# Second attention merged into the loop over the dense experts, on four batches at once

## The diff under test

attention1 and experts1 become one function, `layer1`. While the dense experts of batches 4i to 4i+3 go through their 33 steps, the attention of the next four runs in pieces hung on step numbers, and the gathers and first normalization of the four after these. The attention of the first four runs ahead of that loop, in an iteration of its own (i = -1) without experts. Every attention operation that can now takes four batches in one instruction (512 columns) or four instructions in a row. `low` goes to GpSimd for three of four pairs of experts, the lag of the multiplications down grows from 3 to 5 steps, and `hid` has 8 buffers in place of 4. The attention has two PSUM banks. Loops in registers become loops written out. Loading and splitting `W1` moves into experts0, 208 columns with each of its 40 tiles.

```diff
+W_PART = 208
 # experts0
+            def load_weights(h, p):
+                j = 2 * h + p
+                wait_free(sp, w_split, j, 2)
+                sp.dma_start(stage[:, p, :], g.d_w1[:, ds(W_PART * j, W_PART)]).then_inc(weights_in[p], 16)
+            def weights_high(h, p):
+                j = 2 * h + p
+                act.wait_ge(weights_in[p], 16 * h + 16)
+                A.activation(g.W1_hi[:, ds(W_PART * j, W_PART)], stage[:, p, :], ACT.Copy, scale=W_SCALE).then_inc(w_high, 1)
+            def weights_low(h, p):
+                j = 2 * h + p
+                dve.wait_ge(w_high, j + 1)
+                V.scalar_tensor_tensor(g.W1_lo[:, ds(W_PART * j, W_PART)], stage[:, p, :], W_SCALE, g.W1_hi[:, ds(W_PART * j, W_PART)],
+                                       ALU.mult, ALU.subtract).then_inc(w_split, 1)
...
-def attention1(nc, g):
+def layer1(nc, g):
+        LAG = 5
+        BUF = 8
...
+        psW, psU, psO, psA, psB = g.bank[0:2], g.bank[2:5], g.bank[5], g.bank[6], g.bank[7]
...
 # GpSimd
+            def low(i, f):
+                if f % 4:
+                    pool.wait_ge(high_ready, i * NFT + f + 1)
+                    G.tensor_tensor(hid_lo[:, f % BUF, :], hid[:, f % BUF, :], hid_hi[:, f % BUF, :], ALU.subtract).then_inc(low_pool_ready, 1)
+            for k in range(8):
+                gather(0, k)
...
+            for i in range(-1, NG):
+                for f in range(NS):
+                    if i >= 0 and f >= 1:
+                        low(i, f - 1)
+                    if i + 2 < NG:
+                        if 3 <= f < 11:
+                            gather(i + 2, f - 3)
...
 # VectorE
+            def maximum(n):
+                dve.wait_ge(s_done, n + 1)
...
+                V.tensor_reduce(mx1[:, :], psB[:, 0:LOTS * NK].rearrange("p (b k) -> p b k", b=LOTS), AX, ALU.max).then_inc(mx1_steps, 1)
...
+            def sigmoid(n):
+                dve.wait_ge(en_ready, n + 1)
+                V.tensor_scalar(sig[:, :, :], en[:, :, :], 1.0, None, ALU.add).then_inc(cw_steps, 1)
+                dve.wait_ge(cw_steps, 8 * n + 1)
+                V.reciprocal(sig[:, :, :], sig[:, :, :]).then_inc(cw_steps, 1)
...
+            for i in range(-1, NG):
+                for f in range(NS):
+                    if i >= 0:
+                        if f < NFT:
+                            multiply(i, f)
+                        elif i > 0:
+                            add_x(i - 1)
+                        if f >= 1:
+                            low(i, f - 1)
+                    if i + 1 < NG:
+                        attention(i + 1, f)
+                    if i + 2 < NG:
+                        prepare(i + 2, f)
+            add_x(NG - 1)
 # TensorE
+            def attention(n, f):
+                if f == 0:
+                    turn_xn2(n)
+                if f == 1:
+                    project(n)
+                if f == 3:
+                    scores(n)
+                if f == 8:
+                    turn_p(n)
+                if f == 10:
+                    attend(n)
+                if f == 13:
+                    turn_r(n)
+                if f == 14:
+                    out_project(n)
+                if f == 21:
+                    turn_xn3(n)
+                if f == 22:
+                    affinities(n)
+                if f == 31:
+                    turn_parts(n)
+            for i in range(-1, NG):
                 for f in range(NS):
+                    if i >= 0:
+                        up(i, f)
+                        if f == NFT and i > 0:
+                            turn_sum(i - 1)
+                        if f >= LAG:
+                            down(i, f - LAG)
+                        elif i > 0:
+                            down(i - 1, NS - LAG + f)
+                    if i + 1 < NG:
+                        attention(i + 1, f)
...
-            attention1(nc, g)
-            experts1(nc, g)
+            layer1(nc, g)
```

More of the change, by code:

```diff
@@ L777, in experts0 @@
         slot_steps = sem("slot_steps")
+        stage = sb("stage", [P, 2, W_PART])
+        weights_in, w_high, w_split = [sem("weights_in_even"), sem("weights_in_odd")], sem("w_high"), sem("w_split")
         rows_in, rows_out = [sem("rows_in_even"), sem("rows_in_odd")], [sem("rows_out_even"), sem("rows_out_odd")]
@@ L1378, in experts1 @@
-        block = ctx.enter_context(nc.Block())
-        psW, psU, psO, psR = [g.bank[0], g.bank[1]], [g.bank[2], g.bank[3], g.bank[6]], g.bank[4], g.bank[5]
-        def first(i):
-            return isinstance(i, int) and i == 0
+        gathered = [sem(f"gathered_{j}") for j in range(LOTS)]
+        combined, x2_stats, x2_var, x2_rstd, xn2_ready, bo1_added = (sem("combined"), sem("x2_stats"), sem("x2_var"), sem("x2_rstd"), sem("xn2_ready"),
+                                                                     sem("bo1_added"))
@@ L1384, in _, with gate_slot, sum_slot, low_count @@
+        def gate_slot(i, f):
+            return f if i == 0 else NFT + NS * (i - 1) + f
+        def sum_slot(i):
+            return gate_slot(i + 1, NFT) if i + 1 < NG else gate_slot(i, NFT) + 1
+        def low_count(i, f):
+            per = (NFT // 4) * (1 if f % 4 == 0 else 3)
+            return i * per + (f // 4 if f % 4 == 0 else 3 * (f // 4) + f % 4 - 1) + 1
+        def wait_low(eng, i, f):
+            eng.wait_ge(low_dve_ready if f % 4 == 0 else low_pool_ready, low_count(i, f))
         @block.sync
@@ L1391, in _, with gather, x2_scale, add_bo @@
+            for i in range(NG):
+                sp.wait_ge(gate_used, sum_slot(i) + 1)
+                sp.dma_start(g.d_out[LOTS * i:LOTS * i + LOTS, :, :].rearrange("b p d -> p b d"),
                              res[:, :].rearrange("p (b d) -> p b d", b=LOTS)).then_inc(stored, 16)
             sp.wait_ge(stored, 16 * NG)
+        @block.gpsimd
+        def _(pool):
+            G = nc.gpsimd
+            def gather(n, k):
+                j, c = k // 2, k % 2
+                if n > 0 and k == 0:
+                    pool.wait_ge(combined, 8 * n)
+                G.indirect_dma_start(got[:, j, c, :], None, g.ys[:, :],
+                                     bass.IndirectOffsetOnAxis(g.slots[:, LOTS * n + j, c:c + 1], 0)).then_inc(gathered[j], 16)
+            def x2_scale(n):
+                pool.wait_ge(x2_stats, 8 * n + 8)
+                if n > 0:
+                    pool.wait_ge(xn2_ready, 4 * n)
+                G.tensor_scalar(ve2[:, :], mv2[:, :, 1], EPS, None, ALU.add).then_inc(x2_var, 1)
+                pool.wait_ge(x2_var, n + 1)
+                G.tensor_tensor(rstd2[:, :], ve2[:, :], g.mhalf[:, 0:LOTS], ALU.pow).then_inc(x2_rstd, 1)
+            def add_bo(n):
+                pool.wait_ge(xn2_ready, 4 * n + 4)
+                G.tensor_tensor(lots(g.X, n), lots(g.X, n), bcast(g.rows[:, R_BO1:R_BO1 + P].unsqueeze(1), P, LOTS, P), ALU.add).then_inc(bo1_added, 1)
+            def x3_scale(n):
+                pool.wait_ge(x3_stats, 8 * n + 8)
+                if n > 0:
+                    pool.wait_ge(xn3_ready, 4 * n)
+                G.tensor_scalar(ve3[:, :], mv3[:, :, 1], EPS, None, ALU.add).then_inc(x3_var, 1)
+                pool.wait_ge(x3_var, n + 1)
+                G.tensor_tensor(rstd3[:, :], ve3[:, :], g.mhalf[:, 0:LOTS], ALU.pow).then_inc(x3_rstd, 1)
+            def low(i, f):
[4 more added lines that the diff above has]
+                gather(0, k)
+            x2_scale(0)
+            add_bo(0)
+            for i in range(-1, NG):
[5 more added lines that the diff above has]
+                            gather(i + 2, f - 3)
+                        if f == 26:
+                            x2_scale(i + 2)
+                    if i + 1 < NG and f == 17:
+                        x3_scale(i + 1)
+                    if i + 2 < NG and f == NFT:
+                        add_bo(i + 2)
@@ new lines, in _, with xn2_copy, q_bias, k_bias @@
+        @block.scalar
+        def _(act):
+            A = nc.scalar
+            def xn2_copy(n):
+                act.wait_ge(xn2_turned, n + 1)
+                if n > 0:
+                    act.wait_ge(q_done, n)
+                A.activation(xn2T[:, :], psA[:, :], ACT.Copy).then_inc(xn2T_ready, 1)
+            def q_bias(n):
+                act.wait_ge(q_done, n + 1)
+                if n > 0:
+                    act.wait_ge(s_done, n)
+                A.activation(q1T[:, :], psB[:, :], ACT.Identity, bias=g.cols[:, BQ1:BQ1 + 1]).then_inc(q_ready, 1)
+            def k_bias(n):
+                act.wait_ge(k_done, n + 1)
+                if n > 0:
+                    act.wait_ge(s_done, n)
+                A.activation(k1T[:, :], psA[:, 0:LOTS * NK], ACT.Identity, bias=g.cols[:, BK1:BK1 + 1]).then_inc(k_ready, 1)
+            def exponential(n, j):
+                if j == 0:
+                    act.wait_ge(mx1_steps, 2 * n + 2)
+                    if n > 0:
+                        act.wait_ge(p1_turned, n)
+                        act.wait_ge(rden_ready, n)
```

(275 more changed lines are left out.)

576 lines of the change are left out of this document (228 added, 348 removed).

## What the kernel has to compute

```python
x = x + attention0(ln(x), ctx)            # 16 heads, 120 keys per batch
x = x + experts0(ln(x))                   # 8 experts, 2 per token, hidden 512, gated gelu
# the rest is the part that the change acts on, most of all
q, k, v = ln(x) @ Wq.T + bq, ctx @ Wk.T + bk, ctx @ Wv.T + bv
a = softmax(q @ k.T / sqrt(128)) @ v
x = x + (ln(x) + a) @ Wo.T + bo
t = ln(x)
aff = t @ centroids.T                     # 64 experts
idx = top_k(aff + expert_biases, 8)
w = sigmoid(aff[idx]); w = w / (sum(w) + 1e-8)
h = silu(t @ W_up[e])                     # all 64 experts, hidden 64 each
y = sum_e cw[t, e] * (h @ W_down[e])      # cw is w at the 8 chosen, else 0
x = x + silu(t @ Ws_up) @ Ws_down + y
```

## The kernel as it stood

| | us |
|---|---|
| median of 3 runs (1263.03 to 1265.77) | 1264.23 |
| the profiled execution | 1266.1 |
| its span | 1264.1 |
| TensorE busy | 1018.7 (81%) |
| VectorE busy | 989.4 (78%) |
| ScalarE busy | 751.6 (59%) |
| GpSimd busy | 400.8 (32%) |

### Its profile

One profiled execution on the slowest core, in us unless ns is written; L12 is line 12 of the kernel. 1 busy time (PEld: TensorE's weight loads), 2 busy tenths in 40 slices (PEclk: granted clock), 3 DMA queues, 4 the chain that ended last, 5 costly groups with the idle time before them and its releaser, 6 DMA issues. The chain is left out here.

```text
span 1264.1 us, 33727 instructions
## 1 busy us (share of the span) xinstructions
PE 1018.7 (81%) x8280; PEld 641.3 (51%) x8281; DVE 989.4 (78%) x3267; ACT 751.6 (59%) x1829; POOL 400.8 (32%) x629
## 2 busy tenths in 40 slices
PE   3887777787761489888747776769999999999998
PEld 1555555555541377777635555544444444444443
DVE  3799888888876466666659999988788888888886
ACT  2777666666663365566434444337777777777775
POOL 3456556555533122222277666620000000000000
PEclk9988778778865699999965555559999999999999
DMA  5111111111000222222221111100000000000000
GB/s 156 35 31 40 38 34 32 33 37 37 13 14 15 66 56 64 72 64 67 69 92 47 38 41 42 39 9 1 9 1 8 0 8 8 0 8 5 3 8 9
DMA packets 67797, 42.66 MB, mean 34 GB/s; under 512 B 12897, under 2 KB 65185, under 8 KB 67617
## 3 DMA queue, kind: packets, MB, share of 16 engines
q1 hardware_dynamic: 63648, 33.65, 9.6%
q0 software_dynamic: 4096, 8.40, 2.3%
HBM read 29.40 MB, written 12.62 MB: 33 GB/s over the span
## 5 line engine op out<-in xcount | busy, mean ns | idle before, releaser
L1503 DVE TENSOR_TENSOR hid<-psum,act_out 128x512 f32<-128x512 f32 x256 | 176.9, 691 | 69.3 <-ACT act_out L1466 69.3
L1466 ACT ACTIVATE act_out<-psum 128x512 f32<-128x512 f32 x256 | 152.8, 597 | 109.1 <-PE psum L1415 103.2
L1507 DVE TENSOR_TENSOR hid_lo<-hid,hid_hi 128x512 f16<-128x512 f32 x256 | 174.3, 681 | 5.1 <-ACT hid_hi L1472 5.1
L1472 ACT ACTIVATE hid_hi<-hid 128x512 f16<-128x512 f32 x256 | 159.0, 621 | 0.0
L852 PE MATMUL psum<-x_hi,w 128*128 128x256 f16 x320 | 88.6, 277 | 21.0 <-issue 19.7
L881 POOL TENSOR_TENSOR hid_lo<-hid,hid_hi 128x512 f16<-128x512 f32 x40 | 46.3, 1159 | 167.0 <-ACT hid_hi L910 167.0
L1404 PE MATMUL psum<-CWT,sel 128*128 (+1 forms) x256 | 97.6, 381 | 1.2 <-PEq L976 0.6
L1423 PE MATMUL psum<-hid_hi,W_hi 128*128 128x512 f16 x256 | 97.1, 379 | 0.5 <-DVE hid_lo L1507 0.5
L1413 PE MATMUL psum<-XT_hi,W_hi 128*128 (+1 forms) x256 | 97.5, 381 | 0.0
L1414 PE MATMUL psum<-XT_hi,W_lo 128*128 (+1 forms) x256 | 97.5, 381 | 0.0
L1415 PE MATMUL psum<-XT_lo,W_hi 128*128 (+1 forms) x256 | 97.5, 381 | 0.0
(11 more groups left out here) (244 smaller groups left out, 2637.6 us busy)
## 6 DMA issues: line engine op xcount, KB each, us to landing
xt<-xs SPq DMA_DIRECT2D x40, 128.0 KB, 2.2
ys<-yt SPq DMA_DIRECT2D x40, 128.0 KB, 2.7
w<-in_w_up SPq DMA_DIRECT2D x32, 128.0 KB, 2.1
stage<-in_w SPq DMA_DIRECT2D x32, 128.0 KB, 2.1
b_out<-in_b_down SPq DMA_DIRECT2D x40, 64.0 KB, 2.8
X<-in_x SPq DMA_DIRECT2D x4, 512.0 KB, 7.1
w<-in_w_down SPq DMA_DIRECT2D x32, 64.0 KB, 1.9
out_x<-res SPq DMA_DIRECT2D x8, 256.0 KB, 2.2
```

What stands on the lines that cost most here:

```text
L1466: nc.scalar.activation(to, psU[f % 3][0:rows, :], ACT.Silu, scale=1 / (X_SCALE * W_SCALE)).then_inc(silu_ready, 1)
L1472: nc.scalar.activation(hid_hi[:, f % 4, :], hid[:, f % 4, :], ACT.Copy).then_inc(high_ready, 1)
L1503: V.tensor_tensor(hid[:, f % 4, :], psW[f % 2][:, :], act_out[:, f % 2, :], ALU.mult).then_inc(hid_ready, 1)
L1507: V.tensor_tensor(hid_lo[:, f % 4, :], hid[:, f % 4, :], hid_hi[:, f % 4, :], ALU.subtract).then_inc(low_ready, 1)
```

## Timing with the edit

New time over old: 1.061, so slower.

The changed kernel takes 1343.04 us (median, 1341.52 to 1346.02) against 1264.12 us, a ratio of 1.061 with a 95% interval of 1.0592 to 1.0628. 1185 us was forecast.

The account below looks back on a forecast made before the run. The prediction took TensorE to bound the merged dense groups. Its sum was 636 (start of layer 1) + 3 (splitting weights) + 60 (exposed attention) + 7 x 62 (merged groups) + 52 (last group) = 1185 us, range 1150 to 1222.

Parts of the forecast that it names:

- Splitting the weights between the routed tiles would cost 3 us: In the routed tiles ahead of layer 1: splitting the weights there costs perhaps 3 us.
- the 636: Start of layer 1, when GpSimd starts its gathers: near 636 us, before the 3 us for splitting weights.
- seven groups: Dense groups that also carry the attention of four batches: TensorE 61 to 62 us each, 62 in the sum.
- the 52: Last dense group, without attention beside it: 52 us, as for each of the eight groups before the change.
- The exposed attention of the first four batches at 60 us: Ahead of the dense loop: gathers, then a chain of some 25 hops between engines at 1.2 GHz, estimated at 60 us.
- TensorE as the limit of the dense loop: In the merged dense groups TensorE stays the limit at 61 to 62 us, with VectorE at about 50 us.
- the 61: TensorE's time in a merged group: attention at 2.4 GHz adds 9.5 us, giving 61 to 62 us.
- One microsecond a group for VectorE's bursts: In the dense loop: 1 us a group for bursts such as the reciprocal, against only two banks of spread weights.
- the 50 forecast: VectorE's time in a merged group: 27.5 us of products and low halves plus attention, about 50 us.
- The named way to a slower kernel: Dense loop: in-order attention waits hold TensorE, GpSimd's subtractions slow VectorE; 74 us a group, 1269 us; chance of slower 0.03.

Follow-up runs that it names:

- the run without weights: Against the changed kernel: loading and splitting the expert weights left out, their two arrays set to zero once at the end of the routed tiles; 1233.99 us.

## Afterwards

### Why the prediction was wrong

**The cause of the slowdown.** The load of each share of the dense weights, put into SyncE's order between the routed tiles, waits for the split of the share two tiles earlier, which VectorE does at the very end of a tile. SyncE issues its transfers in the order of its program, so rows, biases and stores of the routed tiles stand behind that wait, and VectorE cannot end its next tile without a store and an output bias that come behind it. Tiles then go one per round trip: 7.86 us a tile in place of 4.71. With that load issued one step later and nothing else changed, a tile took 4.91 us and the kernel 1228.63 us in place of 1343.04, so the one number is worth 114.4 us and turns a loss of 79 us into a gain of 36. With only the store issued one step earlier the kernel still took 1327.61 us, as VectorE then waited for the output bias.

**Splitting the weights between the routed tiles would cost 3 us.** This is the step that failed: layer 1 began at 754.5 us, 118.5 later than the 636 to which the 3 us were added. The prediction gave no working for the term and no wait in it. As work it was of the right order, nearer 8 us: over the first 30 tiles a tile took 5.13 us with the weights loaded one step later, and 4.93 both before the change and without any weights between the tiles, 0.20 us for each of 40. The wait that came with it was put at nothing. With the load one step later layer 1 began at 640.7 us, so the wait is 113.8 of the 118.5 us. It could have been read from the changed kernel before any run: the load has lag 3 and two buffers, the split lag 4 (a piece with lag 3 handles tile j in step j + 3), so in the order of steps the load waits for a split of the step just before, while SyncE's other waits of those loops reach back two or three steps.

**Its size against the forecast.** The forecast sum, 1185, and the span of the profiled run, 1341.3, differ by 156.3 us, and the trace divides them fully: layer 1 starts at 754.5 us in place of 639 (115.5 more), the exposed attention takes 51.6 us in place of 60 (8.4 less), seven groups take 67.8 us in place of 62 (40.6 more), and the last one takes 60.6 us in place of 52 (8.6 more, as the 52 was a mean over groups and left out the run down at the end). The wait is not all of it: with the load one step later the kernel took 1228.63 us, still above the 1222 that ended the stated range, because of the seven groups.

**The exposed attention of the first four batches at 60 us, and TensorE as the limit of the dense loop.** Both were sound. The attention took 51.6 us. TensorE was busy 60.4 us in a group of 67.9, near the 61 that the sum of both kinds of matmul gave, and the rebuilt layer is 42 us shorter than the two stages that it replaces, the load and split of the weights having moved out of it.

**One microsecond a group for VectorE's bursts.** This was right in kind and too small. TensorE idled 55 us in seven groups for VectorE's products and halves of the expert weights, 7.9 us in each, though VectorE was busy only 47 us of a group, less than the 50 forecast. Two causes were found, and each was run by itself, on the kernel with the load one step later. ScalarE now alternates between silu and the exponential inside the dense loop, four table loads of 1.28 us in each group; the longest hold, around the softmax, put 5.75 us between the starts of two silus. With silu in place of the exponentials the kernel took 1191.33 us, 37 us less than 1228.63, and a group 62.6 us in place of 67.8. And VectorE's operations ran longer beside GpSimd's subtractions: 1.66 us in place of 0.70 for the low half of the input. With the subtraction cut to 8 of 512 columns the kernel took 1212.24 us, 16 us less. The table loads could have been counted before any run, as ScalarE's program puts exponentials between silus: four times 1.28 are 5.1 us of ScalarE's time in a group.

The Trainium skill, page "ScalarE: Activation LUTs", section "What ACT_TABLE_LOAD costs", gives 1283 ns for a load and about 2.66 us for a switch with its drain. The trace agrees on the load, 1283 ns, and shows no drain: the load began 0.02 us behind the end of the operation before it, and the next operation 0.01 us behind the load. The Trainium skill, page "GPSIMD Engine Reference", section "1. Specifications", says that GpSimd shares its SBUF interfaces with VectorE, and that operations of VectorE with two SBUF inputs or in a two-port mode contend with it. The trace agrees for two SBUF inputs: the low half of the input grew from 0.70 to 1.66 us, and the products, which read one of their two inputs from PSUM, kept 0.69 us. An operation with one SBUF input, the sum ahead of the reciprocal, grew as well, from 0.28 to 1.01 us; the trace does not show its mode.

**The named way to a slower kernel** was a dense group of 74 us with stalls at many steps. It came in part: GpSimd's subtractions did hold VectorE up, worth 16 us of the kernel's time, and VectorE's slack did not prevent it. But the group stayed at 67.8 us, 5.8 above the forecast and not 12, and the kernel was slower because of a stage that the prediction had dealt with in one sentence.

### What to carry to other kernels

A transfer added to a queue that issues in order is priced by its wait, and not by its bytes: for every wait in that queue, count how many steps it reaches back, and compare it with what already stands there; if it reaches back less, everything behind it takes on its lag. When each engine is less busy than before though work was added, look at the issuing queue's waits first. When two stages are merged, list the functions that ScalarE will alternate between, and which VectorE operations will now run beside GpSimd. A run that leaves work out can bring a cost of its own, as the zeroing did here, so its trace is read before its time is taken as a bound.

### What the runs showed of the hardware

SyncE spaced its issues by some 1.2 to 1.3 us where its program reads a row or an expert's number from a table between them (601.18, 602.36, 603.67, 604.91 us), and by 0.53 us where it reads none (604.91, 605.44 us), though an issue itself is 0.33 to 0.41 us. No run took the reads out. So the five issues of one tile took 4.3 us, half of the round of 8.55 us, and a store behind four of them is late by that much.

The contention with GpSimd falls on VectorE alone in these traces. GpSimd's subtraction took 1.16 us both in the routed tiles (40 times) and in the dense loop (192 times), while VectorE's low half of the input took 0.68 us ahead of the dense loop, 1.66 in it, and 0.70 in it with the subtraction cut short. A reciprocal of 256 columns took 1.75 us in all three.

The rows look like a hold and not like a slower pace: the lengthened operation ends just behind GpSimd's. With the load one step later, a subtraction of GpSimd ended at 878.80 us, and the low half of the input that had begun beside it at 879.36:

```profile
877.65 1.15 POOL L1110 TENSOR_TENSOR hid_lo<-hid,hid_hi 128x512 f16<-128x512 f32 x1 [1.08 <-ACT hid_hi L1442]
```

```profile
877.70 1.66 DVE L1216 SCALAR_TENSOR_TENSOR XT_lo<-xn3T,XT_hi 128x512 f16<-128x512 f32 x1
```

The plainest case is the zeroing in the run without weights: an operation of VectorE on 8 columns, which took 0.16 us with the load one step later, took 14.97, and ended at 636.93 us, 0.02 behind the second of two zeroings of 7.03 us.
